# Loading the first output-projection blocks during the last attention steps, and spreading their products there

## What was changed

The first Wo block no longer goes into the ring but into the buffers of the Q weights, in quarters, each as the heads 29 and 30 have left their buffer, while Q still runs. The next two blocks go into the ring in quarters: the first quarter when Q has ended, one more after each sixth of the score pieces that are left. The first 30 products of 2 tiles (odd cores) or 3 tiles (even cores, which use another order of the PSUM banks) are spread over all steps after Q, instead of over the last two. Such a product waits for the context of its own tile alone.

```diff
+        self.ne = 2 if npe else 3
+        acc_banks = (4, 5, 0, 1, 2, 3, 7, 6) if npe else (4, 5, 7, 0, 1, 2, 3, 6)
...
+        self.q_end = next(d for d in range(self.steps + 1) if self.q_done_before(d) >= len(self.q_tasks))
+        self.first_after = []
+        for c in range(4):
+            step = next(d for d in range(self.steps + 1) if self.q_done_before(d) >= self.first_freed(c))
+            self.first_after.append(self.piece0[step] + 2 * (c % 2))
+        left = self.piece0[self.steps] - self.piece0[self.q_end]
+        self.ring_after = [self.piece0[self.q_end] + min(left, left * j // 6) for j in range(8)]
+        self.fill = [0]
+        for d in range(self.q_end, self.steps):
+            self.fill.append(self.ne * (DC - 2) * (d + 1 - self.q_end) // (self.steps - self.q_end))
...
+    def first_home(self, c):
+        return self.off_wq + 8192 * ((H - 3 + c // 2) % NWQ) + 4096 * (c % 2)
+
+    def first_freed(self, c):
+        return self.q_tasks.index((H - 3 + c // 2, len(self.chunks) - 1)) + 1
...
+            def wide(self, k, kc):
+                if k == 0:
+                    return self.first[kc // 8][:, kc % 8 * FW:(kc % 8 + 1) * FW]
+                return self.ring[k % 2][:, kc * FW:(kc + 1) * FW]
...
+            for c in range(4):
+                g.wait_ge(S["t_q"], r.first_freed(c))
+                g.wait_ge(S["t_s"], r.first_after[c])
+                g.dma_start(out=m.first[c].rearrange("p (k w) -> p k w", k=8),
+                            in_=d_wo[0][:, 8 * c:8 * c + 8, :]).then_inc(S["wf%d" % c], 16)
+
             g.wait_ge(S["t_q"], len(r.q_tasks))
...
+                        if k == 0:
+                            continue
...
                         for c in range(4):
-                            if k >= 2 and c < 3:
+                            if k < 3:
+                                g.wait_ge(S["t_s"], r.ring_after[4 * (k - 1) + c])
+                            if k >= 3 and c < 3:
                                 g.wait_ge(S["t_w"], 3 * (k - 2) + c + 1)
-                            if k >= 2 and c == 3:
+                            if k >= 3 and c == 3:
                                 g.wait_ge(S["t_g"], r.last_job(k - 2) + 1)
...
-                    if first and kc % 8 == 0:
-                        t.wait_ge(S["wb%d%d" % (k % 2, kc // 8)], 16 * (k // 2 + 1))
+                    if first and k == 0 and kc % 8 == 0:
+                        t.wait_ge(S["wf%d" % (kc // 8)], 16)
+                    if first and k and kc % 8 == 0:
+                        t.wait_ge(S["wb%d%d" % (k % 2, kc // 8)], 16 * ((k + 1) // 2))
                     if k == 0 and kc == 0:
-                        t.wait_ge(S["a_ctx"], r.steps - r.nt)
+                        t.wait_ge(S["a_ctx"], r.at(i) - r.nt + 1)
...
-            early = [wide_products(n, 0, DC - 2) for n in range(2)]
+            early = itertools.chain.from_iterable(wide_products(n, 0, DC - 2) for n in range(r.ne))
             for d in range(r.steps):
...
-                    if d >= r.steps - 2:
-                        some(early[d - r.steps + 2], 30 // np_)
+                    if d >= r.q_end:
+                        fill = r.fill[d + 1 - r.q_end] - r.fill[d - r.q_end]
+                        some(early, (c + 1) * fill // np_ - c * fill // np_)
...
-                if d >= r.steps - 2:
-                    for _ in early[d - r.steps + 2]:
-                        pass
...
-            some(wide_products(0, DC - 2, DC), 2)
-            some(wide_products(1, DC - 2, DC), 2)
+            for n in range(r.ne):
+                some(wide_products(n, DC - 2, DC), 2)
             pv(r.steps - 1)
...
-                if kind == "main" and n >= 2:
+                if kind == "main" and n >= r.ne:
```

More of the change, by code:

```diff
@@ L1 @@
+import itertools
 import numpy as np
@@ L42, in pairs @@
     return [(b, min(2, hi - b)) for b in range(lo, hi, 2)]
-ACC_BANKS = (4, 5, 0, 1, 2, 3, 7, 6)
 class Role:
@@ L175, in __init__ @@
         closed = {n: z for z, (kind, n, _) in enumerate(self.seq) if kind == "close"}
-        order = [(z - 8, bk, None) for z, bk in enumerate(ACC_BANKS)]
+        order = [(z - 8, bk, None) for z, bk in enumerate(acc_banks)]
         for z, (kind, n, i) in enumerate(self.seq):
@@ L290, in build_nc @@
             + [f"xr{r}{c}" for r in range(7) for c in range(2)] + ["bb0", "bb1"]
-            + ["lat", "eye"] + [f"out{r}" for r in range(7)] + [f"outr{r}" for r in range(7)]
+            + ["wf0", "wf1", "wf2", "wf3", "lat", "eye"] + [f"out{r}" for r in range(7)] + [f"outr{r}" for r in range(7)]
             + ["t_kv", "t_q", "t_s", "t_pv", "t_t", "t_g", "t_w", "t_h", "t_y",
@@ L335, in __init__ @@
                 self.ring = [vbf(r.off_ring + s * SLOT, DC * FW) for s in range(2)]
+                self.first = [vbf(r.first_home(c), 8 * FW) for c in range(4)]
                 self.lora = [vbf(r.off_ring + s * SLOT + BLK, FW) for s in range(2)]
@@ L416, in pool_program @@
                             g.dma_start(out=m.lora[k % 2], in_=d_lbt[b]).then_inc(S["wl%d" % (k % 2)], 16)
-                        if k == 1:
+                        if k == 2:
                             g.wait_ge(S["t_pv"], r.steps)
@@ L551, in wide_products @@
                 for kc in range(k0, k1):
-                    if first and kc % 8 == 0:
-                        t.wait_ge(S["wb%d%d" % (k % 2, kc // 8)], 16 * (k // 2 + 1))
+                    if first and k == 0 and kc % 8 == 0:
+                        t.wait_ge(S["wf%d" % (kc // 8)], 16)
+                    if first and k and kc % 8 == 0:
+                        t.wait_ge(S["wb%d%d" % (k % 2, kc // 8)], 16 * ((k + 1) // 2))
                     if k == 0 and kc == 0:
-                        t.wait_ge(S["a_ctx"], r.steps - r.nt)
+                        t.wait_ge(S["a_ctx"], r.at(i) - r.nt + 1)
                     if k == 0 and kc == DC - 2:
                         t.wait_ge(S["a_ctx"], r.at(i) + 1)
-                    mm = t.matmul(out, m.ctx[:, kc, i * 128:(i + 1) * 128], m.ring[k % 2][:, kc * FW:(kc + 1) * FW],
+                    mm = t.matmul(out, m.ctx[:, kc, i * 128:(i + 1) * 128], m.wide(k, kc),
                                   start=(kc == 0), stop=(kc == DC - 1 and ph == 0))
```

## What the kernel has to compute

```python
q = x @ Wq;  k, v = split(x @ Wkv)                 # 32 heads of 128, 8 groups
w = softmax(where(causal, -inf, q @ k.T) / sqrt(128))
ctx = w @ v
x = layernorm(x + ctx @ Wo + bo)
x = layernorm(x + x @ W.T + bias + (x @ A.T) @ (B * coef))
```

## Where the time went without the edit

| what | value |
|---|---|
| time, median of 3 runs (lowest to highest) | 2155.35 us (2151.68 to 2158.58) |
| span of the profiled execution, slowest core (core 3) | 2153.8 us |
| spans of the odd cores 1, 3, 5, 7 | 2151.9, 2153.8, 2149.1, 2153.0 us |
| spans of the even cores 0, 2, 4, 6 | 2130.8, 2131.6, 2128.2, 2128.1 us |
| TensorE busy on core 3 | 2041.6 us, 95% |
| VectorE, ScalarE busy on core 3 | 45%, 27% |
| chain of waits that ended last | TensorE 85%, DMA 7%, issue 3%, VectorE 3% |
| of it, transposes (DMA arena<-arena) | 5% |

### Its profile

One profiled execution on the slowest core, in us unless ns is written; L12 is line 12 of the kernel. 1 busy time (PEld: TensorE's weight loads), 2 busy tenths in 40 slices (PEclk: granted clock), 3 DMA queues, 4 the chain that ended last, 5 costly groups with the idle time before them and its releaser, 6 DMA issues.

```text
span 2153.8 us, 43431 instructions; the slowest of 8 cores (2128.1 to 2153.8 us)
## 1 busy us (share of the span) xinstructions
PE 2041.6 (95%) x16800; PEld 1604.4 (74%) x16800; DVE 972.9 (45%) x2064; ACT 577.6 (27%) x853; POOL 241.1 (11%) x415
## 2 busy tenths in 40 slices
PE   4999999997999999999999949999999999999998
PEld 3888888984666665666555527888888788888877
DVE  0000000002888887888777745333323633333326
ACT  0000000002666666666666542000000410000002
POOL 3112222210000000001000000001000101110000
PEclk9999999999999999999999979999999999999999
DMA  9999998766999999999999778755666535555647
GB/s 153 166 165 166 166 185 148 131 117 68 139 150 155 157 155 155 155 148 152 140 140 140 111 140 195 153 122 120 137 126 94 82 51 87 93 100 90 103 81 274
DMA packets 411746, 291.40 MB, mean 135 GB/s; under 512 B 330896, under 2 KB 333072, under 8 KB 411024
## 3 DMA queue, kind: packets, MB, share of 16 engines
q0 software_dynamic: 75440, 174.19, 51.3%
q1 hardware_dynamic: 336096, 114.33, 30.3%
HBM read 367.20 MB, written 14.68 MB: 177 GB/s over the span
## 4 chain that ended last, share of the span: by engine, by line
PE 85%; DMA 7%; issue 3%; DVE 3%; ACT 1%; SPq 1%; POOL 0%; DVEq 0%; POOLq 0%; ACTq 0%
PE P L558 35%; PE P L464 15%; PE P L430 10%; PE P L433 10%; PE P L518 6%; PE P L489 6%; DMA arena<-arena 5%; DMA arena<-xs 2%; PE P L504 1%; DVE arena L742 1%; DMA arena<-wt 1%; PE P L596 1%; PE P L573 1%; SPq L853 1%; DVE arena L818 1%
## 5 line engine op out<-in xcount | busy, mean ns | idle before, releaser
L558 PE MATMUL P<-arena 128*128 128x256 bf16 x7168 | 800.6, 273 | 5.3 <-DMA arena<-wt 5.0
L558 PEld LDWEIGHTS P<-arena 128*128 128x128 bf16 x7168 | 701.4, 98 | 90.4 <-issue 6.9
L464 PE MATMUL P<-arena 128*128 128x384 bf16 (+1 forms) x2048 | 463.4, 356 | 0.8 <-DVE arena L726 0.8
L663 ACT ACTIVATE arena<-arena 128x1280 bf16<-128x1280 f32 (+6 forms) x224 | 377.0, 1683 | 294.9 <-DVE arena L746 235.6
L464 PEld LDWEIGHTS P<-arena 128*128 128x128 bf16 x2048 | 192.2, 99 | 157.8 <-issue 6.2
L798 DVE TENSOR_TENSOR arena<-P,arena 128x256 f32<-128x256 f32 x224 | 95.0, 424 | 467.7 <-PE P L558 236.8
L742 DVE TENSOR_SCALAR_CACHE_REDUCE arena<-P 128x768 f32<-128x768 f32 (+3 forms) x224 | 234.9, 1049 | 109.5 <-PE P L489 93.2
L430 PE MATMUL P<-arena 128*128 128x256 bf16 (+1 forms) x2112 | 250.8, 273 | 28.3 <-DMA arena<-xs 28.3
L489 PE MATMUL P<-arena 128*128 128x512 bf16 (+3 forms) x896 | 235.5, 346 | 23.3 <-ACT arena L651 16.0
L746 DVE TENSOR_SCALAR_CACHE_REDUCE arena<-P,arena 128x640 f32<-128x640 f32 (+3 forms) x224 | 236.5, 1056 | 38.2 <-PE P L492 14.6
L433 PE MATMUL P<-arena 128*128 128x256 bf16 x2048 | 246.6, 273 | 0.0
(11 more groups left out here) (45 smaller groups left out, 852.9 us busy)
## 6 DMA issues: line engine op xcount, KB each, us to landing
arena<-xs POOLq DMA_DIRECT2D x124, 512.0 KB, 26.9
arena<-wq POOLq DMA_DIRECT2D x128, 256.0 KB, 6.1
arena<-wo POOLq DMA_DIRECT2D x64, 512.0 KB, 10.7
arena<-wt POOLq DMA_DIRECT2D x64, 512.0 KB, 9.8
arena<-xo SPq DMA_DIRECT2D x56, 256.0 KB, 7.4
out<-arena SPq DMA_DIRECT2D x14, 768.0 KB, 5.1
arena<-wkv POOLq DMA_DIRECT2D x4, 1024.0 KB, 23.5
arena<-arena SPq DMA_TRANSPOSE x224, 5.3
```

Source lines behind the costliest of these rows:

```text
L464: mm = t.matmul(out, m.wq[h % NWQ][:, kc * 128:(kc + 1) * 128], m.x_own[:, r.run(c), kc, :], start=(kc == 0), stop=(kc == DC - 1))
L558: mm = t.matmul(out, m.ctx[:, kc, i * 128:(i + 1) * 128], m.ring[k % 2][:, kc * FW:(kc + 1) * FW], start=(kc == 0), stop=(kc == DC - 1 and ...
L663: sc.activation(m.p[h][d % 2][:, 0:nk * 128], m.s[h][:, 0:nk * 128], AF.Exp, bias=mx[:, col:col + 1], scale=-1.0, accum_out=ls[:, col:col ...
```

## Expected

The prediction took the odd cores to set the end, their last attention steps hanging on VectorE outside one transpose wait: 2155.35 - 18.5 (wait) + 2 (backlog) - 1.5 (clock and spread products) = 2137 us, 8 times in 10 between 2131 and 2146.

## On the chip

New time over old: 1.0117, so slower.

The kernel became slower: 2180.76 us against 2155.43 us, the medians of four runs each, a ratio of 1.0117 with a 95% interval of 1.0104 to 1.0131. The forecast was 2137 us, in a range of 2131 to 2146 us. Ratios, their intervals and means over runs leave out executions in which some cores were granted a lower clock and took longer (one of these four with the change, at 2225.63 us); medians take in all.

The account below looks back on a forecast made before the run.

Parts of the forecast that it names:

- The wait that was removed: Core 3, attention's last six steps: TensorE's one wait of 18.49 us for a transpose goes, carrying to the end in full.
- The price of a quarter in each step: Six steps after Q: 2.9 us a quarter, 2.2 a transpose, 7.3 a step; backlog up to 5 us, 2 us left.
- The step of 6.5 us: Attention's last steps on core 3, outside the wait: they hang on VectorE, busy 13.06 of 14 us, about 6.5 us each.
- The first block: First Wo block: loaded earlier, when few Q weights are left to load; no price was given.
- The spread products: Wo products over six steps instead of two relieve TensorE in the last steps: 1.5 us gained together with the clock.
- The higher clock: Last steps: the clock that fell to 0.55 stays higher; 1.5 us gained together with the spread products.
- The floor of the even cores: Even cores, at about 2132 us, set the floor of the kernel's time unless they gain as well.
- The other side: Six steps each wait for their quarter to land, 14.9 us: 89 us instead of 66, ending at 2178 us; slower 0.03.

## Review

### Why the prediction was wrong

The main cause of the slowdown: the Wo loads that the change puts among the attention's last transposes slow these down by more than the stall that it removes. With those loads moved behind the attention on the odd cores, and all else of the change kept, the kernel took 2146.48 us instead of 2180.76, a ratio to the kernel before of 0.9951 (0.9934 to 0.9967).

Below, "the tail" is the end of the attention after Q, from the product with V that precedes the removed wait to the last one (1256.1 to 1316.6 us on core 3 before the change), and "the stretch with Q" is the 57 us ahead of it. Their lengths are those of one profiled execution of each kernel.

**The wait that was removed: right.** The prediction named one wait of 18.5 us for a transpose, on the path of the slowest cores, and counted it as gained in full, with 1.5 us more for the clock and for fewer products in the last steps. With no loads in the tail, the tail became 18.8 to 20.0 us shorter on all four odd cores.

**The price of a quarter in each step: the step that failed.** The prediction added up engine time, 2.9 us for a quarter and 2.2 us for each of two transposes, found 7.3 us beside a step of 6.5 us, and said that the two steps between a transpose and its use would hide most of a backlog of up to 5 us: 2 us were left in the sum. In place of these 2 us, the eight quarters cost 34.1 us of tail: 15.9 for the first six and 18.2 for the last two. Two things were wrong in it.

- The sum took the prices of each kind of transfer from stretches where it ran nearly alone. Mixed at that rate, a transpose on core 1 landed after 14.7 us in the median instead of 3.8, and the DMA engines moved 109 GB/s instead of 199. The same working with the shares of that stretch (core 1, 1262 to 1300 us) gives 0.432 x 38 / 4 = 4.1 us for a quarter and 0.816 x 38 / 7 = 4.4 us for a transpose, an estimate of 12.9 us a step instead of 7.3. With a landing time of more than two steps of 6.5 us, the distance of two steps no longer covers it. Against a kernel without loads in the tail, the six quarters at one a step cost 15.9 us of tail, 2.7 each (the kernel with those six alone took 2162.99 us). Four quarters over the same six steps cost only 1.2 us each (2151.55 us with the third block held back). The kernel before had a stretch with the two mixed, at about half a quarter a step: from 700 to 900 us on core 3 transposes landed after 6.0 us instead of 3.8.

```profile
arena<-wq POOLq DMA_DIRECT2D x34, 256.0 KB, 5.9
arena<-arena SPq DMA_TRANSPOSE x60, 6.0
```

- "One quarter into each step" leaves out that there are eight quarters and six steps. The diff's `min(left, left * j // 6)` releases the seventh and the eighth with the last score piece, ahead of the last transposes, behind which no other work is left. TensorE waited 16.62 us there on core 1. Holding back this pair alone brought the time from 2180.76 to 2162.99 us.

The step of 6.5 us itself was about right. The row behind it, VectorE busy for 13.06 of 14 us, shows TensorE busy for all 14 us, so it couldn't tell which of the two sets the pace; with the loads held back VectorE was busy for 23.99 of 26 us and TensorE for 19.76 (core 1, 1264 to 1290 us), which bears the reading out.

**The first block: left out of the sum.** It was said to load "when few Q weights are left to load", with no price. In the kernel before no load at all was issued in that stretch: on core 3 the last quarter of Q weights was issued at 1185 us and the first Wo quarter at 1251 us. The stretch in which the block is loaded became 6.1 us longer in the mean of the odd cores, with single waits for transposes of 5.5 us and, in another run, 8.97 us, and 3.2 to 8.4 us longer in the mean in the six variants of the change that were run, which all keep it. No run took it out alone, so this share is read from traces; on core 1 of the changed kernel, 1.9 us of it is the first spread product's wait for ScalarE to copy the last Q product.

**The spread products: no loss where no load stands among the later transposes.** With eight quarters at once when Q ends, as in the kernel before, the tail became 1.7 us shorter, 1.1 of it a shorter stall, where the prediction took 1.5 us; this is all that the runs show for that term. Beside one quarter a step, putting the products back into the last two steps brought 2172.45 us against 2180.76, few runs and close intervals; why is open. The higher clock came only without the loads: on core 1 the granted clock from 1262 to 1302 us was 0.79 with the change, and 0.59 in the last wait, and 0.96 with the loads held back.

**The floor of the even cores: too firm.** They were put at about 2132 us. With the change they took up to 2147.9 us, and in the run with four quarters over six steps on the odd cores an even core set the time in four of the seven runs that its ratio counts. What makes them vary more is open.

**The sum again**, in means of the odd cores: a tail of 19.3 us less without the stall, 15.9 more for six quarters, 18.2 more for the pair, and 6.1 more in the stretch with Q are 20.9 us. With 2.8 us that these cores were early ahead of it and 0.6 us behind it, that is 17.5 us, the mean growth of their spans. The stretches make up the whole span, so the sum has to come out: it says where the time lies and not why. The slowest core had more than the mean, so that the time rose by 25 us. The prices are those of one execution of each kernel. In the spans of the odd cores, averaged over all runs that the ratios count, the six quarters cost 17.5 us (2155.6 against 2138.1 us without loads in the tail), the pair 11.7 (2167.3 with all eight), four quarters over the six steps 0.7 (2138.8) and eight at once 16.7 (2154.8). The order holds, and the pair's 18.2 us is too high for a mean.

**The other side was named, and its time came out by luck.** The strongest way to a slower kernel was that each step waits for its quarter to land, 14.9 us a step and 2178 us in all. That loads in the steps slow every step was right, and a chance of 0.03 was too little for it. But the steps waited for transposes, and with the six quarters alone the tail was 3.4 us shorter than before, where 89 us instead of 66 would make it 23 us longer; the pair and the first block, which this reckoning doesn't hold, brought the time near 2178 us.

**How a load holds up a transpose: in part.** In the kernel before, from 1260 to 1274 us on core 3, in the middle of its stall, the queue of the loads (q0) and that of the transposes (q1) passed the same number of packets.

```profile
q0 software_dynamic: 731, 2.66, 97.4%
q1 hardware_dynamic: 730, 0.19, 9.6%
```

A load's packet there is about 3.6 KB and a transpose's 0.26 KB (MB by packets), so the transpose got one fourteenth of the bytes that the load did. The Trainium skill, "DMA: Bandwidth & Descriptors", section "Queues, rings and completion order", states that each DMA engine takes turns between the queues that have work for it, one packet at a time. The 731 and 730 packets agree with it. Cutting the loads to 2 KB packets, at the same mean rate but in twice as many pieces, brought the time from 2180.76 to 2165.37 us, which is in line with turns by packet, though the finer spacing may have done it. Taking turns alone doesn't tell why the total falls to about half, from 199 to 109 GB/s, and no run settled it.

### What to carry to other kernels

Ahead of spreading loads to get rid of one stall, add up the DMA time of the stage that they go into, with what it already carries, and treat a step that comes to its full length as a wait in every step: here one lump of eight loads cost some 17 us and the same eight spread out some 30 (17.6 and 34.1 us of tail in single traces, 16.7 and 29.2 us of span over all runs). Loads that can wait until a stage that hangs on short transfers is over belong behind it; two blocks held back that way turned a loss of 1.2% into a gain of 0.5%. Write down when each of N loads is released, the last ones above all: a clamp can send several at once at the worst moment.

### What the runs showed of the hardware that was not expected

- Transposes and loads at one quarter a step slow each other beyond their sum. From 1272 to 1300 us core 1 of the changed kernel moved 84 GB/s with packets in flight nearly all the time; a lump of loads with one transpose moved 203 GB/s (core 3 before, 1260 to 1274 us), and transposes alone 122 GB/s at a DMA share of about 0.74 (core 1, loads held back). At these two rates the 1.25 MB of loads and 1.09 MB of transposes of that stretch would take about 6 and 9 us, an estimate, and not 28. Four quarters over the six steps, mixed with transposes, moved 148 GB/s (core 1, 1250 to 1300 us).

```profile
DMA packets 4702, 2.35 MB, mean 84 GB/s; under 512 B 4397, under 2 KB 4397, under 8 KB 4701
```

- The issue of a transpose itself takes long while loads are in flight. On core 1 it took 1.4 us in the median and 1.9 us at most with the loads held back (1256 to 1305 us), up to 15.4 us in the kernel before, with its lump, and up to 15.8 us with the change; behind the count stand minimum, median and maximum in ns:

```profile
L887 SPq DMA_TRANSPOSE arena<-arena x15: 1198/3582/15767, 1256.2 to 1338.6; - x15
```
